# Sort keys made on TensorE, maxima by parts of a row, and a different split of tile 0 in a two-layer graph-attention kernel

## The chip, the cores and the metric

The kernel runs on one core of a Trainium2 chip. The metric is device microseconds of one launch, the median of three runs. The profile is one further execution, taken with the hardware profiler.

## What is computed

`x` is 8192 x 64, `adj` is an 8192 x 8192 matrix of int32 (0 or 1, about 0.02% ones, most of them in the first rows and columns). Two layers follow each other, cut here to what matters:

```python
h = maximum(layernorm(x), 0)
Wh = h @ W                                   # layer 0; layer 1 uses h itself
e = leaky_relu((Wh @ a1)[:, None] + (Wh @ a2)[None, :], 0.2)
attention = softmax(where(adj > 0, e, -9e15), axis=1)
x = x + elu(attention @ Wh)                  # layer 0
h = maximum(layernorm(x), 0)                 # layer 1: the same with other a's
x = x + relu(softmax(where(adj > 0, leaky(h@b1 + (h@b2).T), -9e15)) @ h)
```

## The kernel before, in words

`adj` (268 MB) is read once, as 64 tiles of 128 rows, each as two halves of 2 MB. The 8 tiles of the *head* are the first 1024 rows, which hold most edges; the 56 of the *tail* have few. For each tile the kernel makes a list of edges, and from then on works on edges alone, in *chunks* of 128 edges. `HEAD_UNITS` gives for each tile its *units*, pairs of (rounds, chunks); tile 0 has 24 chunks, tiles 1 to 7 have 8, 6, 6, 5, 5, 4, 4, a tail tile 2: 174 in all.

**Packing one tile** (step n works on tile n): SP loads the halves into one of two buffers, each load after the cast of tile n-2 has freed its half (L500). ACT casts a half with `Sign` (L728), adds up the row's degree, and for the first half first waits until the edges of tile n-2 are `counted`. PE adds the 16 bits of each of 512 words of a row in PSUM with 16 matmuls (`words_of`, L1447). DVE (`take`) makes the sort keys from PSUM and a word number (L960), and takes the largest eight per round with `max` (L966) and `match_replace` (L970). Tile 0 has 16 rounds, tiles 1 to 3 have 3, all others 2. Then it splits the found words into bits, level by level (L987 to L993; 5 levels for tile 0, 4 in the head, 3 in the tail), ranks the bits (L1003, L1006), counts them, and compares with the degree (L1031).

**Turning ranks into a list** belongs to step n+1: PE sums where each row's edges start (L1456), DVE copies that (L1050) and writes for each unit a matrix of places (L1060), PE multiplies it with the values, 8 x rounds x chunks small matmuls for a unit (`pack_edges`, L1468), and DVE reads the indices from `edges_ps` (L1041, L1043). There is one `place` buffer, so a unit's places wait for the matmuls of the unit before.

**Attention on the list:** POOL gathers each chunk's rows of the table by indirect DMA (L599 in layer 0, L609 in layer 1), DVE makes masks (L1074), PE spreads scores (L1491, L1493), ACT makes slopes (L752), DVE the scores (L1089) and the shift (L1106), ACT the exponentials (L740), PE turns (L1505) and sums (L1516) through a copy by ACT (L761), in *segments* or groups of 4 chunks. These stages lag behind the packing by fixed numbers of steps (`MASK, SCORE, TOP, ATTEND`, plus `LATE = 2`). Steps 30 and 40 (`CATCH_UP`) do two of these windows instead of one. Residual, next layernorm and next table follow in pairs of tiles.

Each engine's order is written out by hand in its `step(n)`. On ACT it is cast of the first half, exponentials of an older tile, cast of the second half, slopes and copies. On DVE the pieces of `others(n)` are slipped in between the dependent instructions of `take(n)`, one at each call of `c(...)`. The column sums of the table (L1238) stand ahead of `take` in step 6 as one DVE instruction, and the table is made on PE and ACT between steps 0 and 1. At the end of layer 0, `judge` raises a flag if any tile held more edges than its units have room for; then a dense version of both layers runs instead. Otherwise layer 1 starts with POOL's gathers.

```python
dve.wait_ge(packs, cur.p * 2 + 2)                                    # L958
c(V.scalar_tensor_tensor(out=keys[:, :], in0=packed[cur.par][:, :],  # L960
  scalar=float(WORDS), in1=word_no[:, :], op0=ALU.mult, op1=ALU.add))
```

Of the kernel before, what the change touches and what calls it, by code (L numbers as in the profile page):

```python
# [6 lines left out]
F16 = mybir.dt.float16  # L7
# [8 lines left out]
P = 128  # L16
# [5 lines left out]
BITS = 16  # L22
# [13 lines left out]
    [(2, 16), (2, 4), (4, 2), (8, 1), (3, 1)], [(3, 8)], [(3, 6)], [(3, 6)],  # L36
    [(2, 5)], [(2, 5)], [(2, 4)], [(2, 4)],
# [4 lines left out]
LEVELS0, LEVELS_HEAD, LEVELS_TAIL = 5, 4, 3  # L42
# [37 lines left out]
def word_rounds_of(p):  # L80

    return sum(r for r, _ in (units_of(p)[:-1] if p == WIDE else units_of(p)))


def take_steps(p):

    rounds, units, levels = word_rounds_of(p), len(units_of(p)), levels_of(p)
    best = 2 * units_of(p)[-1][0] - 1
    return 2 * rounds + 5 + 3 * levels - 2 + 1 + best + 5 + units + (units > 1)
# [102 lines left out]
def gat_kernel(nc, x_d, adj_d, w_d, a0_d, a1_d, out_d):  # L192
# [12 lines left out]
    W0 = word_rounds_of(WIDE)  # L205
    BELOW = max((levels_of(t) - (t == WIDE)) * 8 * word_rounds_of(t) for t in range(NT))
# [11 lines left out]
    with ctx:  # L218
# [14 lines left out]
        signs = [sb(f"signs{b}", [P, HALF], F16) for b in range(2)]  # L233
# [10 lines left out]
        weights = sb("weights", [P, BITS * P], F16)  # L244
# [3 lines left out]
        word_no = sb("word_no", [P, WORDS])  # L248
# [3 lines left out]
        eps = sb("eps", [P, 1])  # L252


        keys = sb("keys", [P, WORDS])
        kept = sb("kept", [P, WORDS])
        found = sb("found", [P, 8 * W0])
        found_i = sb("found_i", [P, 8 * W0], I32)
        word_of = sb("word_of", [P, 8 * W0], I32)
        bits_i = sb("bits_i", [P, 8 * W0], I32)  # L260
        bits = sb("bits", [P, 8 * W0])
        top_bit = sb("top_bit", [P, 8 * W0])
# [6 lines left out]
        degree = [sb(f"degree{b}", [P, 2]) for b in range(2)]  # L269
        total = sb("total", [P, 1])  # L270
        place = sb("place", [P, KMAX + EMAX], F16)
# [77 lines left out]
        pool_1, pool_2, h_summed = sem("pool_sum_step"), sem("pool_x_step"), sem("h_summed")  # L349
        dve_v, dots_made, act_r = sem("dve_var_step"), sem("dots_made"), sem("act_root_step")  # L350
# [52 lines left out]
        dve_consts = 1 + room_runs + BITS + 1  # L403
# [45 lines left out]
        def rows_dma(eng, to_dram, ap_d, ap3, s):  # L449

            for part, view in ((slice(0, HEAD), head_of(ap_d)), (slice(HEAD, NT), tail_of(ap_d))):
                a, b = (view, ap3[:, part, :]) if to_dram else (ap3[:, part, :], view)
                eng.dma_start(a, b).then_inc(s, 16)

# [119 lines left out]
        def _(pool):  # L574
            G = nc.gpsimd

            def make_consts():
# [8 lines left out]
                G.iota(word_no[:, :], [[1, WORDS]], base=-OFFSET, channel_multiplier=0,  # L586
# [68 lines left out]

            make_consts()
            for n in range(steps_until(RESIDUAL + 1)):
# [13 lines left out]
        def _(act):  # L671
# [47 lines left out]
            def cast(cur, h):  # L719
                act.wait_ge(adj_in[cur.par][h], cur.pair * 16 + 16)  # L720
                if h == 0 and cur.p >= 2:

                    act.wait_ge(counted, cur.p - 1)
                if cur.p >= 1:
# [4 lines left out]
                             accum_out=degree[cur.par][:, h:h + 1]).then_inc(casts, 1)  # L729
# [123 lines left out]
            act.wait_ge(dve_c, 1)  # L853
# [37 lines left out]
        def _(dve):  # L891
            V = nc.vector

            def make_consts():
                c = Steps(dve, dve_c)
                c.inc(V.memset(eps[:, :], EPS))
                at = 0
# [4 lines left out]
                dve.wait_ge(consts, 8)  # L902
                for b in range(BITS):
                    c.inc(V.tensor_scalar(weights[:, b * P:(b + 1) * P], identity[:, :], float(1 << b),
# [47 lines left out]
            def take(cur, between):  # L952
# [3 lines left out]
                rounds = word_rounds_of(cur.p)  # L956
                n, levels = 8 * rounds, cur.levels
# [677 lines left out]
```

## Time and profile before

| | us |
|---|---|
| median of three runs (1139.02 to 1139.97) | 1139.95 |
| the profiled execution | 1140.95 |
| its span in the profile | 1139.1 |
| DVE busy | 759.5 |
| ACT busy | 724.5 |
| POOL busy | 455.8 |

The span leaves 1.85 us of the profiled execution outside. Busy shares are means over stages with different limits, so they are to be read stage by stage: up to about 320 us the head, to 848 us the tail's stream of `adj`, to 907 us the drain of layer 0, then layer 1.

### The profile page before, as it was taken

To read this page: it belongs to the slowest core of one execution; us is meant where nothing else is said; L and a number is where in the kernel's file an instruction comes from. 1 tells how busy PE (TensorE), PEld (TensorE's weight loads), DVE (VectorE), ACT (ScalarE), POOL (GpSimd) and SP (SyncE) were. 2 spreads that over 40 slices of the span, in tenths; PEclk is the share of its full clock that TensorE was granted. 3 is DMA by queue.
4 is the path that set the end of the run, shared out by engine and by line. 5 is a ranking of instruction groups with operands and counts; after the bars stand their busy time and mean duration, and the time that the engine had idled before them with its cause. 6 is when DMAs were issued, how large, how long until landed. Compare 5 with 4: busy or idle time off the path is not lost.

```text
span 1139.1 us, 21799 instructions
## 1 busy us (share of the span) xinstructions
PE 790.4 (69%) x6473; PEld 558.1 (49%) x6473; DVE 759.5 (67%) x4167; ACT 724.5 (64%) x1019; POOL 455.8 (40%) x616
## 2 busy tenths in 40 slices
PE   0895656677777777767776777777776166888676
PEld 0664435465444444434444444444444055777666
DVE  7761667535558777866777678777876753466765
ACT  4441442566678898868887888889884322455444
POOL 1000672202132433423424244343343477777773
PEclk9855766797788888868887888888885555977876
DMA  8549694567799999979998999999960022222221
GB/s 352 241 101 196 179 313 161 165 227 271 272 346 405 415 406 419 419 307 378 398 417 343 375 399 420 420 414 417 419 271 15 18 27 33 28 42 41 41 37 36
DMA packets 51416, 290.01 MB, mean 255 GB/s; under 512 B 27296, under 2 KB 29216, under 8 KB 34784
## 3 DMA queue, kind: packets, MB, share of 16 engines
q1 hardware_dynamic: 31936, 274.85, 60.1%
q0 software_dynamic: 11136, 11.60, 7.5%
q10 hardware_dynamic: 8224, 2.13, 2.5%
q8 instruction: 54, 0.88, 0.3%
q14 instruction: 66, 0.54, 0.1%
HBM read 282.20 MB, written 6.36 MB: 253 GB/s over the span
## 4 chain that ended last, share of the span: by engine, by line
POOL 15%; PE 12%; DVE 10%; issue 10%; ACT 6%; DMA 2%; DVEq 0%; POOLq 0%; ACTq 0%
POOL adj L609 14%; PE packed L1447 8%; ACT signs L728 5%; DVE keys L960 2%; DMA adj<-in_adj 2%; PE edges_ps L1468 1%; PE sum_ps L1516 1%; DVE found L966 1%; DVE kept L970 1%; DVE place L1060 1%; DVE ranked L1003 0%; DVE stats L1148 0%; PE s_ps L1491 0%; DVE lower L1006 0%; DVE top_bit L991 0%
## 5 line engine op out<-in xcount | busy, mean ns | idle before, releaser
L728 ACT ACTIVATE signs<-adj 128x4096 f16<-128x4096 int32 x128 | 461.4, 3605 | 60.3 <-DVE missed L1031 56.6
L1447 PE MATMUL packed<-signs,weights 128*128 128x512 f16 x1024 | 336.9, 491 | 73.0 <-ACT signs L728 72.0
L599 POOL DMA_INDIRECT rows<-table,index_all x174 | 167.4, 962 | 303.5 <-DVE index_all L1041 146.8
L1447 PEld LDWEIGHTS packed<-signs,weights 128*128 128x128 f16 x1024 | 117.1, 122 | 237.9 <-issue 102.7
L609 POOL DMA_INDIRECT adj<-table,index_all x174 | 165.2, 949 | 61.7 <-issue 61.7
L1468 PE MATMUL edges_ps<-values,place 128*128 128x3 f16 x3032 | 90.0, 166 | 131.6 <-DVE place L1060 116.1
L1468 PEld LDWEIGHTS edges_ps<-values,place 128*128 128x128 f16 x3032 | 83.9, 99 | 137.5 <-DVE place L1060 121.8
L960 DVE SCALAR_TENSOR_TENSOR keys<-packed,word_no 128x512 f32<-128x512 f32 x64 | 44.2, 691 | 156.5 <-PE packed L1447 156.5
L740 ACT ACTIVATE scores<-scores,shift 128x256 f32<-128x256 f32 (+4 forms) x126 | 69.4, 550 | 89.5 <-DVE shift L1106 89.3
L641 POOL TENSOR_SCALAR pair_b<-pair_b 128x128 f32<-128x128 f32 x32 | 17.3, 541 | 236.7 <-ACT pair_b L781 236.5
L1491 PE MATMUL s_ps<-identity,adj 128*128 128x128 f32 x234 | 63.9, 396 | 41.6 <-DMA adj<-table,index_all 39.9
L1491 PEld LDWEIGHTS s_ps<-identity,rows 128*128 128x128 f32 x348 | 77.6, 255 | 23.9 <-issue 13.6
L752 ACT ACTIVATE agg<-s_ps,s_slope 128x256 f32<-128x256 f32 (+2 forms) x74 | 37.2, 503 | 76.7 <-issue 50.3
L1491 PE MATMUL s_ps<-identity,rows 128*128 128x128 f32 x348 | 82.2, 358 | 3.0 <-DVE top L1089 2.3
L1074 DVE TENSOR_SCALAR mask<-edge_no,target_all 128x128 bf16<-128x128 int16 x348 | 77.2, 273 | 4.3 <-PE s_ps L1493 2.9
L1493 PE MATMUL s_ps<-masked_identity,mask 128*128 128x128 bf16 x291 | 75.2, 258 | 0.0
L1491 PEld LDWEIGHTS s_ps<-identity,adj 128*128 128x128 f32 x234 | 49.1, 260 | 50.6 <-DMA adj<-table,index_all 47.0
L1516 PE MATMUL sum_ps<-rows,probsT 128*128 128x64 f32 x348 | 66.7, 337 | 10.2 <-DVE acc L1122 8.0
L752 ACT ACTIVATE slope<-s_ps,s_slope 128x256 f32<-128x256 f32 (+2 forms) x50 | 25.1, 503 | 64.1 <-issue 39.1
L1516 PEld LDWEIGHTS sum_ps<-rows,probsT 128*128 128x128 f32 x348 | 57.7, 242 | 13.0 <-issue 9.1
L761 ACT COPY probsT<-turned_ps 128x256 f32<-128x256 f32 (+1 forms) x111 | 45.0, 405 | 18.2 <-PE turned_ps L1505 16.0
L966 DVE MAX8 found<-keys 128x8 f32<-128x512 f32 x74 | 51.4, 695 | 6.4
(165 smaller groups left out, 1531.6 us busy)
## 6 DMA issues: line engine op xcount, KB each, us to landing
adj<-in_adj SPq DMA_DIRECT2D x128, 2048.0 KB, 11.9
rows<-table,index_all POOLq DMA_INDIRECT x174, 6.4
adj<-table,index_all POOLq DMA_INDIRECT x174, 2.6
table<-table SPq DMA_DIRECT2D x32, 65.0 KB, 11.2
out<-x_all SPq DMA_DIRECT2D x16, 128.0 KB, 1.8
table<-table ACTq DMA_DIRECT2D x1, 1820.0 KB, 38.1
x_all<-in_x SPq DMA_DIRECT2D x1, 1792.0 KB, 7.6
table<-table ACTq DMA_DIRECT2D x1, 260.0 KB, 5.6
```

The costliest lines, as they stand in the source:

```text
L599: G.indirect_dma_start(chunk_rows(L, cur, c), None, table_d[L.n], bass.IndirectOffsetOnAxis(ap=col(index_all, cur.chunk + c), axis=0)).the ...
L609: G.indirect_dma_start(chunk_rows(L, s.tile, c), None, table_d[L.n], bass.IndirectOffsetOnAxis(ap=col(index_all, s.tile.chunk + c), axis=0 ...
L728: A.activation(signs[h][:, :], adj[cur.par][:, h * HALF:(h + 1) * HALF], ACT.Sign, accum_out=degree[cur.par][:, h:h + 1]).then_inc(casts, 1)
L740: A.activation(sc, sc, ACT.Exp, bias=shift[t.par][:, :], accum_out=den[:, t.den:t.den + 1]).then_inc(L.probs, 1)
L960: c(V.scalar_tensor_tensor(out=keys[:, :], in0=packed[cur.par][:, :], scalar=float(WORDS), in1=word_no[:, :], op0=ALU.mult, op1=ALU.add))
L966: c(V.max(best, src[:, :]))
L1074: last = V.tensor_scalar(masks[g % MASKS][:, c * P:(c + 1) * P], edge_no[:, KMAX + 1:KMAX + 1 + P], col(target_all, t.chunk + c0 + c), Non ...
L1447: last = T.matmul(packed[cur.par][:, :], weights[:, bit * P:(bit + 1) * P], signs[h][:, b * WORDS:(b + 1) * WORDS], start=(bit == 0), stop ...
L1468: last = T.matmul(edges_ps[:, at:at + 3], place[:, src:src + P], values[t.par][:, 3 * (slot + k):3 * (slot + k) + 3], start=(k == 0), stop ...
L1491: T.matmul(out, chunk_rows(L, t, c0 + c)[:, D:D + 1].to_broadcast((P, P)), identity[:, :], start=True, stop=False)
L1493: last = T.matmul(out, masks[g % MASKS][:, c * P:(c + 1) * P], masked_identity[:, :], start=False, stop=True)
L1516: last = T.matmul(sum_buffer(L, t)[:, 0:D], probs_buffer(t, k)[:, (c % 4) * P:(c % 4 + 1) * P], chunk_rows(L, t, c)[:, 0:D], start=(c == 0 ...
```

## The change

1. *Keys.* The cast has a bias of -0.5, so signs are +1 and -1 in BF16; a first matmul (`weights` bit 0 with `word_row`) is issued ahead of the cast's wait, and 16 more give the finished key. The multiplication of L960 is gone. The `counted` wait moves from ACT's cast to PE. 
2. *Parts.* `max` reads the keys in PSUM directly, with strides: the words with even and with odd numbers (2 parts), or every fourth (4 parts). The copies to be replaced are in `kept`. Pieces of `others(n)` begin only after the last round.
3. *Units and levels.* Chunks: tile 0 19 instead of 24, tile 3 5 instead of 6, tile 5 4 instead of 5: 167 in all. Levels 3 in the whole head but tile 0.
4. *Tile 0 over two steps.* Step 1 packs its first unit, step 2 the other four; `place` has two buffers, and odd tiles' edges go to `starts_ps`.
5. *Column sums* on POOL, as a tree of additions right after the constants. The degree check moves to `judge`, and `counted` is raised before the last three instructions of `take`.

Units, levels and parts:

```diff
 HEAD_UNITS = [
-    [(2, 16), (2, 4), (4, 2), (8, 1), (3, 1)], [(3, 8)], [(3, 6)], [(3, 6)],
-    [(2, 5)], [(2, 5)], [(2, 4)], [(2, 4)],
+    [(2, 8), (6, 1), (2, 8), (6, 1), (3, 1)], [(3, 8)], [(3, 6)], [(3, 5)],
+    [(2, 5)], [(2, 4)], [(2, 4)], [(2, 4)],
 ]
...
-LEVELS0, LEVELS_HEAD, LEVELS_TAIL = 5, 4, 3
+
+HEAD_PARTS = [(2, 8), (2, 2), (2, 2), (2, 2), (4, 1), (4, 1), (4, 1), (4, 1)]
+TAIL_PARTS = (2, 1)
+
+LEVELS0, LEVELS_HEAD, LEVELS_TAIL = 5, 3, 3
```

POOL:

```diff
+            def sum_columns(B):
+
+                c = Steps(pool, pool_h)
+                half = agg[:, SZ // 2:SZ]
+                pool.wait_ge(B.rows, NT // 4)
+                n = NT // 2
+                c(G.tensor_tensor(by_tile(half), table3[:, 0:n, 0:D], table3[:, n:NT, 0:D], ALU.add))
+                while n > 2:
+                    n //= 2
+                    c(G.tensor_tensor(half[:, 0:n * D], half[:, 0:n * D], half[:, n * D:2 * n * D], ALU.add))
+                G.tensor_tensor(h_sum[:, 0:D], half[:, 0:D], half[:, D:2 * D], ALU.add).then_inc(B.summed, 1)
+
             make_consts()
+            sum_columns(first_table)
```

ACT:

```diff
             def cast(cur, h):
                 act.wait_ge(adj_in[cur.par][h], cur.pair * 16 + 16)
-                if h == 0 and cur.p >= 2:
-
-                    act.wait_ge(counted, cur.p - 1)
```

DVE, in `take`, `others`, `place_of` and `step`:

```diff
-                c(V.scalar_tensor_tensor(out=keys[:, :], in0=packed[cur.par][:, :], scalar=float(WORDS),
-                                         in1=word_no[:, :], op0=ALU.mult, op1=ALU.add))
-                src = keys
+                keys = packed[cur.par][:, :].rearrange("p (w s) -> p s w", s=parts)
+                left = kept[:, :].rearrange("p (s w) -> p s w", s=parts)
                 for r in range(rounds):
-                    best = found[:, 8 * r:8 * r + 8]
-                    gate(dve)
-                    c(V.max(best, src[:, :]))
+                    src = left if r else keys
+                    best = [found[:, 8 * (rounds * k + r):8 * (rounds * k + r) + 8] for k in range(parts)]
+                    for k in range(parts):
+                        gate(dve)
+                        c.inc(V.max(best[k], src[:, k, :]))
+                    c.wait()
                     if r < rounds - 1:
-                        gate(dve)
-                        dst = kept if src is keys else keys
-                        c(V.match_replace(dst[:, :], best, src[:, :], USED))
-                        src = dst
+                        for k in range(parts):
+                            gate(dve)
+                            c.inc(V.match_replace(left[:, k, :], best[k], src[:, k, :], USED))
+                        c.wait()
+                next(between, None)
...
                 c.wait()
+                dve.sem_inc(counted, 1)
...
+                if t2 and t2.wide:
+                    yield from place_of(t2, LATER_UNITS)
+                if t1:
+                    yield from first_of(t1)
+                    yield from place_of(t1, FIRST_UNITS if t1.wide else range(len(t1.units)))
...
+                for u in units:
+                    r, chunks = cur.units[u]
+                    if cur.unit + u >= 2:
+
+                        dve.wait_ge(edged, cur.unit + u - 1)
...
-                if n == LATE + SCORE - 1:
-                    sum_columns(first_table)
```

PE, in `words_of`, `starts` and `step`:

```diff
+                if h == 0:
+                    if cur.p >= 2:
+
+                        pe.wait_ge(counted, cur.p - 1)
+                    T.matmul(packed[cur.par][:, :], weights[:, 0:P], word_row[:, :], start=True, stop=False)
                 pe.wait_ge(casts, cur.p * 2 + (h + 1))
...
                 pe.wait_ge(counted, t.p + 1)
+                if t.p >= 2 and t.par == 0:
+
+                    pe.wait_ge(targeted, t.p)
...
                     words_of(cur, 1)
+                if t2 and t2.wide:
+                    pack_edges(t2, LATER_UNITS)
                 if t1:
                     starts(t1)
-                    pack_edges(t1)
+                    pack_edges(t1, FIRST_UNITS if t1.wide else range(len(t1.units)))
```

## Rows read from the trace of the kernel before

**Rows 1.** Stretches: busy us (instructions) of PE, PEld, DVE, ACT, POOL; clock, DMA share, GB/s.

```profile
120.00:320.00 200.00, 136.96 (x1469) 98.44 (x1469) 112.77 (x531) 105.30 (x91) 67.97 (x78) 0.74 0.71 238
320.00:848.00 528.00, 390.41 (x3048) 236.91 (x3047) 399.53 (x2480) 449.06 (x526) 191.63 (x302) 0.81 0.97 393
848.00:907.00 59.00, 26.19 (x195) 19.03 (x195) 41.20 (x271) 25.82 (x66) 25.23 (x48) 0.60 0.08 16
907.00:1139.00 232.00, 167.71 (x1046) 151.77 (x1046) 134.65 (x679) 99.78 (x277) 165.20 (x174) 0.73 0.23 35
```

**Rows 2.** Chain of waits (SP, ACT): us in total, times, longest.

```profile
SPq L500 <- ACT signs L728: 771.5, 124, 33.8
...
ACT signs L728 <- DVE missed L1031: 56.6, 4, 30.5
```

**Rows 3.** Timeline of DVE, tiles 1 to 5: start, us, line [idle before <- releaser].

```profile
83.50 0.69 DVE L960 SCALAR_TENSOR_TENSOR keys<-packed,word_no 128x512 f32<-128x512 f32 x1 [8.09 <-PE packed L1447]
...
136.18 0.68 DVE L960 SCALAR_TENSOR_TENSOR keys<-packed,word_no 128x512 f32<-128x512 f32 x1
...
167.51 7.82 DVE L1238 TENSOR_REDUCE h_sum<-table 128x64 f32<-128x4096 f32 x1
175.25 0.68 DVE L960 SCALAR_TENSOR_TENSOR keys<-packed,word_no 128x512 f32<-128x512 f32 x1
```

**Rows 4.** Timeline of PE, the same stretch and tile 0.

```profile
103.01 0.72 PE L1468 MATMUL edges_ps<-values,place 128*128 128x3 f16 x21 [9.04 <-issue]
...
138.14 4.12 PE L1468 MATMUL edges_ps<-values,place 128*128 128x3 f16 x144 [1.24 <-DVE place L1060]
142.11 5.81 PE L1447 MATMUL packed<-signs,weights 128*128 128x512 f16 x16
...
160.68 0.27 PE L1468 MATMUL edges_ps<-values,place 128*128 128x3 f16 x4 [3.51 <-issue]
...
195.64 0.74 PE L1491 MATMUL s_ps<-identity,rows 128*128 128x128 f32 x2
```

**Rows 5.** Timeline of ACT: the copy ahead of the cast of tile 14, and later casts.

```profile
320.12 0.27 ACT L761 COPY probsT<-turned_ps 128x128 f32<-128x128 f32 x1 [3.98 <-PE turned_ps L1505]
...
492.66 3.60 ACT L728 ACTIVATE signs<-adj 128x4096 f16<-128x4096 int32 x1
...
505.85 3.60 ACT L728 ACTIVATE signs<-adj 128x4096 f16<-128x4096 int32 x1
...
697.24 3.60 ACT L728 ACTIVATE signs<-adj 128x4096 f16<-128x4096 int32 x1
...
717.93 3.60 ACT L728 ACTIVATE signs<-adj 128x4096 f16<-128x4096 int32 x1
...
847.74 3.62 ACT L728 ACTIVATE signs<-adj 128x4096 f16<-128x4096 int32 x1 [0.97 <-DMA adj<-in_adj]
```

**Rows 6.** DMA issues of adj, 660 to 700, then 780 to 820: median us to landing.

```profile
adj<-in_adj SPq DMA_DIRECT2D x7, 2048.0 KB, 11.9
adj<-in_adj SPq DMA_DIRECT2D x8, 2048.0 KB, 16.0
```

**Rows 7.** A group of DVE by shape: count, busy us, mean ns, idle before.

```profile
L966 DVE MAX8 found<-keys 128x8 f32<-128x512 f32 x74 | 51.4, 695 | 6.4
```

**Rows 8.** Timeline of DVE: a short maximum, two strided reads of PSUM.

```profile
113.42 0.21 DVE L1041 TENSOR_REDUCE index_all<-edges_ps 128x24 uint32<-128x48 f32 x1 [0.82 <-PE edges_ps L1468]
...
148.16 0.26 DVE L1003 MAX8 ranked<-lower 128x8 f32<-128x96 f32 x1
...
852.20 0.15 DVE L1041 TENSOR_REDUCE index_all<-edges_ps 128x2 uint32<-128x4 f32 x1
```

**Rows 9.** Timeline of POOL: its first gather, and an addition of two operands.

```profile
117.36 1.13 POOL L599 DMA_INDIRECT rows<-table,index_all  x1 [112.80 <-DMA table<-table]
...
264.24 0.46 POOL L633 TENSOR_TENSOR pair_a<-pair_a,pair_b 128x128 f32<-128x128 f32 x1 [0.18 <-POOL pair_b L628]
```

**Rows 10.** Gathers of layer 1, one line: ns min/median/max, first and last start.

```profile
L609 POOL DMA_INDIRECT adj<-table,index_all x174: 940/944/1112, 907.1 to 1124.0; - x174
```

More of the change, by code:

```diff
@@ L77, in segments_of, with parts_of, words_of_row, ranked_rounds_of @@
     return [(c, min(SEG, n - c)) for c in range(0, n, SEG)]
-def word_rounds_of(p):
-    return sum(r for r, _ in (units_of(p)[:-1] if p == WIDE else units_of(p)))
+def parts_of(p):
+    t = ORDER[p]
+    return HEAD_PARTS[t] if t < HEAD else TAIL_PARTS
+def words_of_row(p):
+    parts, rounds = parts_of(p)
+    return 8 * parts * rounds
+def ranked_rounds_of(p):
+    return units_of(p)[-1][0]
 def take_steps(p):
-    rounds, units, levels = word_rounds_of(p), len(units_of(p)), levels_of(p)
-    best = 2 * units_of(p)[-1][0] - 1
-    return 2 * rounds + 5 + 3 * levels - 2 + 1 + best + 5 + units + (units > 1)
+    (parts, rounds), units, levels = parts_of(p), len(units_of(p)), levels_of(p)
+    return (parts * (2 * rounds - 1) + 5 + 3 * levels - 2 + 1 + 2 * ranked_rounds_of(p) - 1 + 5 + units
+            + (units > 1))
 class Tile:
@@ L453, in rows_dma, with edges_at @@
                 eng.dma_start(a, b).then_inc(s, 16)
+        def edges_at(tile, c, n=1):
+            at = 64 + 3 * c
+            return (edges_ps, starts_ps)[tile.par][:, at:at + 3 * n]
         def scores_of(tile):
@@ L1216, in others @@
                         yield from score(L, w.back(TOP))
-                if Window(n).back(1):
-                    yield from index_of(Window(n).back(1))
+                if t2 and t2.wide:
+                    yield from index_of(t2)
+                if t1 and not t1.wide:
+                    yield from index_of(t1)
                 for w in windows:
@@ L1457, in starts, with pack_edges @@
                          stop=True).then_inc(summed, 1)
-            def pack_edges(t):
-                slot, chunk = 0, 0
-                for u, (r, chunks) in enumerate(t.units):
+            def pack_edges(t, units):
+                for u in units:
+                    r, chunks = t.units[u]
+                    slot, chunk = (sum(at[j] for at in t.units[:u]) for j in range(2))
                     pe.wait_ge(placed, t.unit + (u + 1))
                     for c in range(chunks):
-                        at = 3 * (chunk + c)
                         for k in range(8 * r):
-                            src = 8 * r - k + c * P
-                            last = T.matmul(edges_ps[:, at:at + 3], place[:, src:src + P],
-                                            values[t.par][:, 3 * (slot + k):3 * (slot + k) + 3],
-                                            start=(k == 0), stop=(k == 8 * r - 1))
+                            src, v = 8 * r - k + c * P, 3 * (8 * slot + k)
+                            last = T.matmul(edges_at(t, chunk + c), place[(t.unit + u) % 2][:, src:src + P],
+                                            values[t.par][:, v:v + 3], start=(k == 0), stop=(k == 8 * r - 1))
                     last.then_inc(edged, 1)
-                    slot += 8 * r
-                    chunk += chunks
             def spread_s2(L, t, k):
```

98 lines of the change are left out of this document (50 added, 48 removed).

## The prediction

> **What bounds the kernel now.** I read the stretches first, then the chain of waits, then the timelines of DVE, PE and ACT at the seams. The reader is to see four stages with different limits [rows 1]. From 120 to 320 us no engine is full (DVE 113 of 200 us, ACT 105) and the DMA share is 0.71: steps wait for each other. From 320 to 848 us the DMA share is 0.97. From 848 to 907 us layer 0 drains. From 907 us POOL is busy 165 of 232 us, in gathers alone.
>
> SP waited 771.5 us for casts, so loads follow the casts, and ACT's casts waited 56.6 us in only 4 places for DVE's count [rows 2]. These four are in the head. There `take` of tiles 1 and 2 fills 83.50 to 136.18, tiles 3 and 4 fill 136.18 to 167.51, then DVE sums columns for 7.82 us, and tile 5 starts at 175.25 [rows 3]. Inside `take` DVE also waits for the small matmuls of the tile before. PE ran 144 of them in 4.12 us (28.6 ns each) and the 16 packing matmuls in 5.81 us, and stood still for 9.04 us and 3.51 us with no releaser but "issue" [rows 4].
>
> In the stream a pair of tiles takes 20.69 us (697.24 to 717.93), 10.35 a tile, and the cast after the doubled step 30 is 13.19 us behind the one before it, where 20.69/4 = 5.2 is the mean [rows 5]. In the undisturbed steps no cast waits for its data, yet a load issued at 660 to 700 lands after 11.9 us, and one at 780 to 820 after 16.0 [rows 6]. So two limits lie side by side: a loop of the engines at 10.35, and loads that fall behind by 4.1 us in 120 us (11.6 tiles), 0.35 a tile. I read this as DMA sustaining about 10.70 us a tile, with a queue that hid it to the last cast, the first to wait for data (0.97 us) [rows 5].
>
> **Prices.** The maximum of 512 words costs 0.695 [rows 7], that of 96 costs 0.26 [rows 8]; `match_replace` passes over the same words and I price it alike. The line between gives 0.43 for 256. It reads PSUM with a stride, which no row shows for `max`; but L1041 reads `edges_ps` with a stride, 0.21 for 48 elements and 0.15 for 4, 1.4 ns an element [rows 8]. Bounds for 256: 0.43 and, adding 256 x 1.4 to 0.15, 0.51; the worst strided row is the column sum, 7.82/4096 = 1.9 ns [rows 3], so 0.65. I take 0.43, as the PSUM row is nearer and small. The Trainium skill ("SBUF — State Buffer", Door 1: The DMA port swizzle) says that PSUM has lines of 8 bytes and that access with gaps is markedly slower for matmuls. It would put the price at the upper end; the strided PSUM row does not bear it out. Neither 0.51 nor 0.65 changes the sum below by more than 1 us.
>
> **The change, part by part.**
> *Steps 1 and 2.* Tile 1 no longer waits for all of tile 0's list, but step 2 packs four units of tile 0 and tile 1. Pieces start only after the rounds, so PE's small matmuls begin about 3.9 us into a step with 3 rounds before: two rounds by parts are 4 maxima and 2 replacements, about 3.0 us with their gaps, then the copy and places, 0.9. Chain: 3.9 + 128 x 0.0286 = 3.7 + packing of tile 2 6.2 (17 matmuls for 16) + tile 2's own rounds and first place 3.5 + 248 x 0.0286 = 7.1 + starts, copy, places 1.6 + 192 x 0.0286 = 5.5 + packing of tile 3 6.2 = 37.7. The issue stall may vanish (0) or come back (9.0); the instruction stream is the same length there and the table's store still runs, so I take 9.0: 46.7 against 52.7, **-6.0**.
> *Steps 3 and 4.* PE: 3.9 + 4.1 + 6.2 = 14.2, and with four short maxima and 5 chunks 2.0 + 3.4 + 6.2 = 11.6, plus the stall of 3.5 (bounds 0 and 3.5, taken whole for the same reason): 29.3 against 31.3, **-2.0**. DVE, rid of key, one round and one level, is then 1 to 2 us ahead of PE: the next thing late is PE.
> *Column sums.* **-7.8** from DVE. On POOL they are 4096 element additions a row. POOL's 128 cost 0.46, and its first gather came at 117.36, held by the store of the table [rows 9]: at most 32 x 0.46 = 14.7 us, begun before tile 1's key at 83.50 [rows 3], done by 98: nothing, unless it lasts over 33 us. The Trainium skill ("SBUF — State Buffer", Who interferes with whom) has POOL's reads contend with DVE instructions of two SBUF inputs. At worst the few in `take` of tile 1 stretch, under 2 us and off PE's chain.
> *Rest of the head, steps 5 to 13.* One segment fewer in tile 0: a chunk's spread is at most 0.74 [rows 4] and half that at the higher clock, so 1.5 to 3.0 for four, 2.2 taken, and its turn and sum a little less, 1.5. A chunk fewer in tiles 3 and 5 gives 1.0 by the same row, places 0.2 earlier in seven steps 1.4: together 6.1. Step 13 had a second group of tile 5; ACT waited 3.98 us for it and copied it at 320.12, right ahead of the cast of tile 14 at 320.3 [rows 5]. With 4 chunks it is gone: 4.6. **-10.7**. The cast of tile 14 is then at 320.3 - 26.5.
> *ACT's wait moved to PE.* The casts run ahead, but PE waited there anyway: nothing by itself. Queued behind PE's new waits are the key's first matmul, and for even tiles the starts; both were released a step earlier.
> *Stream.* The path from the packed words to the shift loses key, one maximum and one replacement (3 x 0.69, less what `place` and the mask hid of it) and gains two maxima (0.9): 1.1, the loop falls to about 9.2. Then loads pace it. From the cast of tile 14 to that of tile 63 it took 847.74 - 320.3 = 527.4 for 49 tiles. With the loop no longer the limit, the queue is full at steps 30 and 40, and covers their delays. From tile 20 on, 43 tiles x 10.70 = 460 against 471, and 1 us before: **-12**. Bounds: 0 (its present mean, 10.76) and -20 (49 x 10.35).
> *PE's 17th matmul* stands ahead of a wait: nothing in the stream; without that cover 64 x 0.36 = 23 us.
> *Drain.* The last `take` is about 2.5 shorter, `judge` has four instructions more (0.5): **-2**.
> *Layer 1.* 173 intervals in 216.9 us, 1.254 each, without a larger gap [rows 10]. Seven fewer: **-8.8** (bounds -8 and -9.5).
>
> **Sum:** 6.0 + 2.0 + 7.8 + 10.7 + 12 + 2 + 8.8 = 49.3. Against the profiled execution's 1140.95 (1 us over the median, the span being 1139.1) this gives 1091.7; I say 1091.
>
> **Rivals.**
> 1. *The stream gives nothing*: the delays of steps 30 and 40 stay, or DMA's mean is 10.76 whatever the queue. For it: 0.97 DMA share already. 1091 + 12 = 1103.
> 2. *The head gives half*: `take`'s pieces come later, and wherever PE waits for a place, it now waits through the rounds. For it: PE is next in line in steps 3 and 4. 26.5/2 less: 1104.
> 3. *The stalls go and loads are faster than I think*: without the 9.0 and 3.5, and with the stream at 10.35 (8 us more), 1091 - 20 = 1071. For it: the queue's growth is inferred from medians of landing times.
> 4. *Slower: strided maxima.* In 56 tail steps two maxima of 256 stand on the loop. Slack is 10.70 - 9.2 = 1.5 us a step, and the rest of the change is worth 49. It decides from 49/49 + 1.5 = 2.5 us more per step on, 1.7 us a maximum or 6.6 ns an element. At 2.0 us each: 3.1 - 1.5 = 1.6 x 49 = 80, 1091 + 80 = 1171. Against it: the strided reads at 1.4 and 1.9 ns [rows 3, 8]. The rule of the Trainium skill on PSUM lines ("SBUF — State Buffer", Door 1: The DMA port swizzle) is the one that points this way; the trace so far does not agree with it for VectorE's reads.
> 5. *The change doesn't do what it says*: if a row has more words in one part, or a tile more edges, than there is now room for, the dense path runs. `adj` would be read twice more, 537 MB at 393 GB/s [rows 1], over 1.3 ms added. The trace does not show the counts; the tail's half of 8 words a part is ample for some 2 edges a row.
> 6. *Parts cancel* to no change, 1140: only if head and stream both give nothing and layer 1 loses its 8.8 elsewhere.
>
> **How the numbers follow.** Forecast 0.46, rival 1 0.20, rival 2 0.12, rival 3 0.16, rival 4 0.03, rival 5 0.01, rival 6 0.02. A measurement of this kernel tells a difference of about 0.2% from none. Faster 0.94, same 0.02, slower 0.04. Own range of the forecast 1080 to 1102 (stalls half gone, stream half). The range reaches from rival 3 with layer 1 at its best, 1067, to rivals 1 and 2 in part together, 1113.
>
> **What would show it.** Tile 3's first maximum near 130 us, tile 5's near 160; the cast of tile 14 near 294; a maximum of 256 at 0.43; casts of the stream waiting for adj, landing near 17 us throughout, and no hole in DMA at steps 30 and 40; the last cast pair near 809; gathers of layer 1 as 167 at 1.25. The forecast is wrong if casts of the stream still wait for the shift, if PE's stalls grow, or if maxima from PSUM cost over 1 us.

## The result, and the profile after

The changed kernel takes 1081.62 us (median of 4 runs, 1079.65 to 1085.85), the one before 1139.49 on the same chip (4 runs, 1137.61 to 1139.97). The ratio is 0.948, interval 0.945 to 0.952: 58 us less, where 49 were forecast. The profiled execution took 1081.1 us, its span is 1079.4; against the span of 1139.1 before, that is 59.7.

The stretches of the changed kernel, with the columns of [rows 1]: the head from 100 us to the cast of tile 14, the stream, the drain of layer 0, layer 1.

```profile
100.00:284.00 184.00, 131.27 (x1600) 95.49 (x1612) 74.21 (x464) 102.12 (x89) 63.54 (x73) 0.76 0.76 274
284.00:794.00 510.00, 367.39 (x3070) 230.78 (x3117) 312.97 (x2280) 454.40 (x520) 189.56 (x300) 0.86 1.00 409
794.00:850.00 56.00, 27.50 (x209) 20.01 (x208) 36.37 (x257) 29.79 (x70) 26.34 (x50) 0.64 0.10 25
850.00:1079.00 229.00, 160.53 (x1006) 145.25 (x1006) 135.20 (x692) 97.43 (x275) 158.81 (x167) 0.73 0.21 35
```

The stream's DMA share rose from 0.97 to 1.00. The same is seen in the chain that ended last: in its second half it runs from a load of `adj`, 17.2 to 17.6 us from issue to landing, to a cast, and from there to the load that this cast set free. Start, length and what it is:

```profile
696.53 17.23 DMA adj<-in_adj
713.90 3.31 ACT signs L762
717.73 17.37 DMA adj<-in_adj
```

Groups of ACT, with busy time, mean ns, and the idle time before them by releaser. The casts now wait for `adj` (26.0 us, 1.6 before), and the wait of `probs` for DVE's `shift` is down to 28.2 (89.3 before); 18.3 of it still fall in the stream. A cast has become 0.1 us longer than the 3.60 of [rows 5].

```profile
L762 ACT ACTIVATE signs<-adj,minus_half 128x4096 bf16<-128x4096 int32 x128 | 473.6, 3701 | 68.3 <-DMA adj<-in_adj 26.0 <-PE packed L1497 23.7 <-issue 18.5
L774 ACT ACTIVATE scores<-scores,shift 128x256 f32<-128x256 f32 (+4 forms) x126 | 68.5, 544 | 28.3 <-DVE shift L1144 28.2
```

Timeline of DVE: the first maxima of tiles 1 to 5, and in the second line the second round of tile 1, which reads SBUF; to be laid beside [rows 3]. Tile 3 starts 10.1 us earlier than before, tile 5 21.8.

```profile
84.98 0.77 DVE L1002 MAX8 found<-packed 128x8 f32<-128x256 f32 x2 [22.11 <-PE packed L1497]
...
86.92 0.76 DVE L1002 MAX8 found<-kept 128x8 f32<-128x256 f32 x2
...
98.70 0.76 DVE L1002 MAX8 found<-packed 128x8 f32<-128x256 f32 x2 [4.08 <-PE packed L1497]
...
126.12 0.76 DVE L1002 MAX8 found<-packed 128x8 f32<-128x256 f32 x2 [2.01 <-PE packed L1497]
...
142.94 0.89 DVE L1002 MAX8 found<-packed 128x8 f32<-128x128 f32 x4 [0.64 <-PE packed L1497]
...
153.44 0.89 DVE L1002 MAX8 found<-packed 128x8 f32<-128x128 f32 x4 [0.76 <-PE packed L1497]
```

Timeline of PE in steps 1 and 2, beside [rows 4]. PE waits 4.05 and 3.19 us for DVE's `place`, which comes after the rounds. The stall of 9.04 with no releaser but "issue" is now 1.06 + 2.26 + 1.44 = 4.8, and the packing 5.3 to 5.4.

```profile
89.01 3.91 PE L1521 MATMUL edges_ps<-values,place 128*128 128x3 f16 x128 [4.05 <-DVE place L1098]
93.16 5.40 PE L1497 MATMUL packed<-signs,weights 128*128 128x512 bf16 x16 [0.24 <-issue]
...
101.75 2.41 PE L1521 MATMUL edges_ps<-values,place 128*128 128x3 f16 x88 [3.19 <-DVE place L1098]
...
105.22 3.66 PE L1521 MATMUL edges_ps<-values,place 128*128 128x3 f16 x128 [1.06 <-issue]
...
111.14 1.02 PE L1521 MATMUL edges_ps<-values,place 128*128 128x3 f16 x32 [2.26 <-issue]
...
117.61 2.83 PE L1521 MATMUL starts_ps<-values,place 128*128 128x3 f16 x98 [1.44 <-issue]
```

Timeline of POOL, beside [rows 9]: the column sums take 10 us and are done at 89.7. The first gather comes 9.7 us later than before. The second line is the gathers of layer 1, as in [rows 10].

```profile
79.54 4.55 POOL L686 TENSOR_TENSOR agg<-table 128x2048 f32<-128x2048 f32 x1 [75.84 <-ACT table L747]
84.17 5.09 POOL L689 TENSOR_TENSOR agg<-agg 128x1024 f32<-128x1024 f32 x4
89.34 0.35 POOL L690 TENSOR_TENSOR h_sum<-agg 128x64 f32<-128x64 f32 x1
127.10 1.13 POOL L623 DMA_INDIRECT rows<-table,index_all  x1 [37.41 <-DMA table<-table]
```

```profile
L633 POOL DMA_INDIRECT adj<-table,index_all x167: 940/944/1092, 855.2 to 1063.7; - x167
```

Seams of the two traces, in us (M is the first maximum of a tile, or its key before; C its first cast; G the gathers of layer 1):

| | before | after | stretch, gain | forecast |
|---|---|---|---|---|
| M1 | 83.50 | 84.98 | to M1: -1.5 | 0 |
| M3 | 136.18 | 126.12 | M1 to M3: 11.5 | 6.0 |
| M5 | 175.25 | 153.44 | M3 to M5: 11.8 | 2.0 + 7.8 |
| C14 | 320.31 | 283.67 | M5 to C14: 14.8 | 10.7 |
| C63 | 847.74 | 798.98 | C14 to C63: 12.1 | 12 |
| G first | 907.1 | 855.2 | C63 to G: 3.1 | 2 |
| G last | 1124.0 | 1063.7 | G: 8.5 | 8.8 |

The last gather to the end takes 0.7 more, so the sum is 59.6, which but for rounding is the 59.7 of the spans.

### The profile page after: what moved, and what is told of

The parts are those of the page before. It is cut to its first block and busy times, and to the rows that moved or that the text cites. A ratio compares the mean times of both kernels' runs of the same rounds, so it can differ in the third digit from the quotient of the medians.

```text
span 1079.4 us, 21059 instructions
## 1 busy us (share of the span) xinstructions
PE 746.6 (69%) x6254; PEld 533.8 (49%) x6317; DVE 617.2 (57%) x3888; ACT 731.6 (68%) x1011; POOL 450.8 (42%) x608
## 5 line engine op out<-in xcount | busy, mean ns | idle before, releaser
L762 ACT ACTIVATE signs<-adj,minus_half 128x4096 bf16<-128x4096 int32 x128 | 473.6, 3701 | 68.3 <-DMA adj<-in_adj 26.0
L1497 PE MATMUL packed<-signs,weights 128*128 128x512 bf16 x1024 | 313.6, 463 | 86.0 <-ACT signs L762 81.3
L1497 PEld LDWEIGHTS packed<-signs,weights 128*128 128x128 bf16 x1024 | 111.1, 114 | 236.8 <-ACT signs L762 95.3
L1002 DVE MAX8 found<-packed 128x8 f32<-128x256 f32 (+1 forms) x136 | 49.6, 408 | 264.9 <-PE packed L1497 264.8
L665 POOL TENSOR_SCALAR pair_b<-pair_b 128x128 f32<-128x128 f32 x32 | 17.3, 541 | 232.4 <-ACT pair_b L815 232.3
L1521 PE MATMUL edges_ps<-values,place 128*128 128x3 f16 x1560 | 46.0, 165 | 65.1 <-DVE place L1098 59.0
L774 ACT ACTIVATE scores<-scores,shift 128x256 f32<-128x256 f32 (+4 forms) x126 | 68.5, 544 | 28.3 <-DVE shift L1144 28.2
L786 ACT ACTIVATE agg<-s_ps,s_slope 128x256 f32<-128x256 f32 (+3 forms) x72 | 36.0, 500 | 63.4 <-issue 52.2
L1521 PEld LDWEIGHTS edges_ps<-values,place 128*128 128x128 f16 x1560 | 42.9, 99 | 68.5 <-DVE place L1098 62.1
L1521 PE MATMUL starts_ps<-values,place 128*128 128x3 f16 x1336 | 39.4, 165 | 51.5 <-DVE place L1098 50.1
L1566 PE MATMUL sum_ps<-rows,probsT 128*128 128x64 f32 x334 | 59.6, 318 | 11.5 <-DVE acc L1160 9.1
L1521 PEld LDWEIGHTS starts_ps<-values,place 128*128 128x128 f16 x1336 | 36.6, 98 | 54.2 <-DVE place L1098 52.7
L1566 PEld LDWEIGHTS sum_ps<-rows,probsT 128*128 128x128 f32 x334 | 51.3, 225 | 14.3 <-issue 10.1
## 6 DMA issues: line engine op xcount, KB each, us to landing
table<-table ACTq DMA_DIRECT2D x1, 1820.0 KB, 46.9
```

The source lines that it names most:

```text
L762: A.activation(signs[h][:, :], adj[cur.par][:, h * HALF:(h + 1) * HALF], ACT.Sign, bias=minus_half[:, :], accum_out=col(degree_all, 2 * cu ...
L774: A.activation(sc, sc, ACT.Exp, bias=shift[t.par][:, :], accum_out=den[:, t.den:t.den + 1]).then_inc(L.probs, 1)
L786: A.activation(slopes_of[g % 3][:, 0:n * P], s2_buffer(L, g)[:, 0:n * P], ACT.Relu, bias=col(s1_slope[L.n], t.id), scale=RISE).then_inc(L. ...
L1002: c.inc(V.max(best[k], src[:, k, :]))
L1497: last = T.matmul(packed[cur.par][:, :], weights[:, bit * P:(bit + 1) * P], signs[h][:, b * WORDS:(b + 1) * WORDS], start=False, stop=(bit ...
L1521: last = T.matmul(edges_at(t, chunk + c), place[(t.unit + u) % 2][:, src:src + P], values[t.par][:, v:v + 3], start=(k == 0), stop=(k == 8 ...
```

## The experiments

Every kernel ran beside the one before; ratios are to that, with their interval. A difference between two kernels is told from their traces' seams, and each trace is one execution, so a seam carries noise. From M1 to M3 the changed kernel and two that differ only in later steps took 41.1, 43.9 (`thin_after`) and 44.0 (`tiles35_chunks`), as the first issue stall of step 2 was 1.06, 2.92 and 3.70. So 3 us in that stretch prove nothing. At C14 the noise is larger. Up to there `thin_after` is the changed kernel and `thin_before` the one before, but for loads that are already shorter. The cast of tile 14 in the changed kernel and in `thin_after`, then in the kernel before and in `thin_before`:

```profile
283.67 3.72 ACT L762 ACTIVATE signs<-adj,minus_half 128x4096 bf16<-128x4096 int32 x1
```

```profile
291.62 3.72 ACT L762 ACTIVATE signs<-adj,minus_half 128x4096 bf16<-128x4096 int32 x1
```

```profile
320.31 3.62 ACT L728 ACTIVATE signs<-adj 128x4096 f16<-128x4096 int32 x1
```

```profile
326.10 3.62 ACT L728 ACTIVATE signs<-adj 128x4096 f16<-128x4096 int32 x1
```

That is 8.0 and 5.8 us between equal heads. So a single C14 that differs by less than 8 us proves nothing, and a delay at C14 is given below twice, against the changed kernel and, in brackets, against `thin_after`.

### What paces the stream: fewer bytes

In both kernels, from tile 14 on (`thin_after`, `thin_before`):

```diff
-                        cols = slice(h * HALF, (h + 1) * HALF)
+                        cols = slice(h * HALF, h * HALF + (HALF if cur.p < 14 else HALF * 3 // 4))
```

The last quarter of each half of `adj` isn't loaded; every instruction stays, on old data.

> The changed kernel with three quarters of each half of adj loaded from tile 14 on (the last quarter keeps the words of an older tile, so later lists are of mixed rows). Theory, loads pace the changed stream at 10.66 us a tile: with a quarter less to load, casts never wait for adj and the pace falls to that of the engines' loop, 9.8 to 10.1 by the catching-up steps behind step 31; 49 tiles give 25 to 35 us less, 1047 to 1057. Rival, the loop of the engines paces it: the pace stays 10.6 and the time 1078 to 1084.

> The kernel before with the same cut of the loads (the last quarter of each half left out from tile 14 on). Theory, its stream runs at the pace of the loop of the engines, 10.35 us a tile, with delays at the doubled steps that loads can't help: at most 5 us less, 1134 to 1140. Rival, it was paced by loads: the stream falls by the same 25 to 35 us as in the changed kernel or more, 1105 to 1115.

Measured: with a quarter of the bytes gone the kernel before stays where it was (ratio 1.001, 0.998 to 1.004; C14 to C63 525.3 us, 527.4 with all bytes), and the changed one gains (0.932, 0.927 to 0.937; 489.0, against 515.3). So loads set nothing in the stream before, and they do after: of the 38.4 us that the engines' loop gave (527.4 to 489.0), 12.1 could be used. Windows 300:440 of `thin_after`, then of `thin_before`, columns as above:

```profile
300.00:440.00 140.00, 105.16 (x929) 66.69 (x942) 90.45 (x646) 134.12 (x152) 55.91 (x90) 0.89 0.93 331
```

```profile
300.00:440.00 140.00, 105.57 (x810) 65.34 (x811) 98.54 (x587) 116.54 (x132) 46.31 (x74) 0.80 0.82 288
```

ACT is busy 134 of 140 us in the first: it has no room left either. The loop took 9.6 to 9.7 a tile in the undisturbed steps, not the 9.2 of the prediction. The time of `thin_after`, 1064.4, lies above the 1047 to 1057 expected of it: its stream fell by 26.3 us, as expected, but its head was 8 us longer.

### The halves of the row

First all tiles in one part (`whole_row`: `HEAD_PARTS = [(1, 16), (1, 3), ...]`, `TAIL_PARTS = (1, 2)`, the units unchanged, tile 0 with 19 chunks).

> The changed kernel with one part a row: maxima over all 512 words straight from PSUM, 16, 3 and 2 rounds, each followed by a replacement, pieces still after the last round. Theory: in a tail step two maxima of 0.7 and a replacement of 0.75 with gaps, 2.4 us, stand where 0.93 stood, and the loop grows from about 9.9 to 11.3 us, over the 10.66 of the loads: 49 x 0.65 = 32 us more in the stream and 5 to 8 in the head, 1117 to 1125. Rival, the stream is bound by loads with slack enough to hide it: 1087 to 1092. A maximum of 512 from PSUM should take 0.70 as from SBUF.

It took 16313 us, the dense path. The likely reason is that with one part the first 16 slots of tile 0 hold more edges than their unit's 8 chunks have room for; no run shows the counts. That says nothing of the price of the halves. It does give the price of rival 5, which had only the reading of `adj` in it (over 1.3 ms) and is 15.2 ms. The next kernel, `parts_one`, keeps tile 0 in two parts:

```diff
-HEAD_PARTS = [(2, 8), (2, 2), (2, 2), (2, 2), (4, 1), (4, 1), (4, 1), (4, 1)]
-TAIL_PARTS = (2, 1)
+HEAD_PARTS = [(2, 8), (1, 3), (1, 3), (1, 3), (1, 2), (1, 2), (1, 2), (1, 2)]
+TAIL_PARTS = (1, 2)
```

> The changed kernel with the maxima taken over whole rows again: one part for tiles 1 to 63 (3 rounds in tiles 1 to 3, 2 in the others), tile 0 still in two parts of 8 rounds, since with one part its first 16 edges a row do not fit its chunks. In a tail step three passes over 512 words (3 x 0.70 = 2.1 us) stand in place of two of 256 (2 x 0.41 = 0.8): 1.3 us more on the path from the packed words to the shift. Theory 1 (this path is what the loop of the engines waits for; with fewer bytes it ran at 9.7 a tile): the loop becomes 9.7 + 1.3 = 11.0, over the 10.5 at which loads go, and 49 tiles lose about 25 us; with 5 in the head the time is 1.026 times that of the changed kernel, 0.973 of the one before. Rival (with ScalarE busy 134 of 140 us the loop at 9.7 is ScalarE's, and the path to the shift alone is before's 10.35 less the key's 0.7 = 9.65): the stream loses nothing or under 5 us, only the head 3 to 8; the time is 0.952 to 0.960 of the one before.

Measured: 1170.7 us, ratio 1.022 (1.017 to 1.028), slower than the kernel before. Both theories were too low. C14 comes 26.9 us (18.9) later than in the changed kernel, and C14 to C63 takes 577.1 instead of 515.3, 1.26 more a tile. Timelines of `parts_one`, DVE and then PE, over one step:

```profile
485.96 0.70 DVE L1002 MAX8 found<-packed 128x8 f32<-128x512 f32 x1 [2.34 <-PE packed L1497]
...
488.81 0.29 DVE L1098 TENSOR_SCALAR place<-edge_no,first_all 128x272 f16<-128x272 int16 x1
```

```profile
489.16 0.98 PE L1521 MATMUL starts_ps<-values,place 128*128 128x3 f16 x32 [3.23 <-DVE place L1098]
...
500.13 1.04 PE L1521 MATMUL edges_ps<-values,place 128*128 128x3 f16 x32 [3.22 <-DVE place L1098]
```

The same places in the changed kernel:

```profile
483.53 0.76 DVE L1002 MAX8 found<-packed 128x8 f32<-128x256 f32 x2 [3.07 <-PE packed L1497]
...
484.69 0.29 DVE L1098 TENSOR_SCALAR place<-edge_no,first_all 128x272 f16<-128x272 int16 x1
```

```profile
485.04 0.96 PE L1521 MATMUL starts_ps<-values,place 128*128 128x3 f16 x32 [1.53 <-DVE place L1098]
```

Here is the loop. `place` follows the rounds: 488.81 - 485.96 = 2.85 us after the first maximum with whole rows, 484.69 - 483.53 = 1.16 with halves. PE stands for `place` (3.23 or 1.53), its 32 small matmuls go ahead of the next tile's packing, and that frees the next maximum: 500.13 - 489.16 = 10.97 a tile here, over what loads need. Over the undisturbed steps of the stream the mean is 11.5 a tile, 1.9 more than the 9.6 of the loop in `thin_after`, and 1.7 of that is `place` coming later. The kernel before put `place` between the rounds, DVE and then PE:

```profile
488.13 0.69 DVE L960 SCALAR_TENSOR_TENSOR keys<-packed,word_no 128x512 f32<-128x512 f32 x1 [3.51 <-PE packed L1447]
...
489.58 0.27 DVE L1060 TENSOR_SCALAR place<-edge_no,first_all 128x272 f16<-128x272 int16 x1
```

```profile
489.91 0.96 PE L1468 MATMUL edges_ps<-values,place 128*128 128x3 f16 x32 [1.70 <-DVE place L1060]
```

That is 1.45 after the key, and PE stood 1.70 for it. The change moves the pieces behind the rounds, and with halved rounds this costs nothing that shows; whole rows with the pieces between them weren't run in the changed kernel.

### The pieces between the rounds again

`early_pieces` puts them back, with the halves:

```diff
+                    next(between, None)
                     c.wait()
...
+                        next(between, None)
                         c.wait()
-                next(between, None)
```

> The changed kernel with one piece of the older tiles let in behind each set of maxima and each set of replacements, not only behind the last round. Theory: in steps 1 to 3 the place comes about 2 us earlier and PE waits that much less (PE stood 3.2 to 4.1 us waiting for it): tile 5's first maximum 4 to 6 us earlier; in the stream loads hide it, 1075 to 1079. Rival, the small matmuls are not on the chain: 1080 to 1083, or slower, where a piece that waits holds up the rounds.

Ratio 0.949 (0.944 to 0.954), against 0.948: no gain. Tile 2's first maximum came 2.7 us earlier (96.01), but tile 3's and tile 5's did not (126.43 and 153.44). With halves the place of the pieces is worth nothing that shows.

### Tile 0's and the head's chunks

`chunks_back` has the old number of chunks: 24 in tile 0 (12 in its first unit, 9 in its third), one more in tiles 3 and 5. Two more kernels do one of these alone (`tile0_chunks`, `tiles35_chunks`).

```diff
-    [(2, 8), (6, 1), (2, 8), (6, 1), (3, 1)], [(3, 8)], [(3, 6)], [(3, 5)],
-    [(2, 5)], [(2, 4)], [(2, 4)], [(2, 4)],
+    [(2, 12), (6, 1), (2, 9), (6, 1), (3, 1)], [(3, 8)], [(3, 6)], [(3, 6)],
+    [(2, 5)], [(2, 5)], [(2, 4)], [(2, 4)],
```

> The changed kernel with the old number of chunks: 24 in tile 0 as (2,12), (6,1), (2,9), (6,1), (3,1), 6 in tile 3, 5 in tile 5. Theory: gathers of layer 1 start to end 8.8 us longer; the cast of tile 14 10 to 12 us later (a segment of tile 0, 96 more small matmuls of 0.029 in its packing, the second group of tile 5); the stream unchanged: 1099 to 1103. Rival, chunks cost only in layer 1 as the head waits for something else: 1089 to 1092.

Ratio 0.978 (0.973 to 0.983), 1118.1 us: dearer than expected, as 1103 would be 0.968. C14 moves 30.3 us (22.3), to 313.95, not some 11. The two parts:

> The changed kernel with 24 chunks for tile 0 again instead of 19 (12 in its first unit, 9 in its third), tiles 3 and 5 as changed. With chunks back for tile 0 and for tiles 3 and 5 together the time was 0.978 of the one before, against 0.948: 8.8 us of it in layer 1, 30 us by the cast of tile 14. Theory 1 (tile 0's chunks make the head: more of them are placed in steps 1 and 2, and a sixth segment is spread, masked and scored in one step): the cast of tile 14 comes 20 to 27 us later than in the changed kernel, layer 1 takes 6.3 more, the time is 0.971 to 0.977. Rival (it is the second group of tile 5, for which ScalarE waits right ahead of the cast of tile 14): cast 14 only 4 to 8 later, 0.958 to 0.961.

> The changed kernel with one chunk more in tiles 3 and 5 (6 and 5 again), tile 0 as changed. Theory 1 (the head is made by tile 0): the cast of tile 14 2 to 6 us later, of it 4 or so in the wait for tile 5's second group, layer 1 2.5 more, the time 0.952 to 0.956 of the one before. Rival (the second groups make it): cast 14 15 to 25 later, 0.963 to 0.971.

Tile 0 alone: ratio 0.971 (0.966 to 0.976), C14 24.0 (16.0) later. Tiles 3 and 5 alone: 0.956 (0.951 to 0.961), C14 11.5 (3.6) later, of which 3.1 had come before any of their chunks (M3) and 3.8 is ACT's wait for tile 5's second group, as in [rows 5]. The two add up to 35.5 where both together gave 30.3, which is within the noise above. Theory 1 holds for both by their ratios; the rivals' (0.958 to 0.961 and 0.963 to 0.971) lie outside the intervals. But the reason given for tile 0's price was wrong in its main part. Timeline of PE in `tile0_chunks`:

```profile
174.79 0.80 PE L1541 MATMUL s_ps<-identity,rows 128*128 128x128 f32 x2 [10.38 <-DMA rows<-table,index_all]
```

PE stood 10.4 us for rows that POOL had yet to gather: the first segment of tile 0 waits until all its chunks are gathered. Gathers leave POOL one every 1.25 us and begin when the table's store has landed: 117.36 to 123.29 in four traces of the kernel before and its variants, 127.10 to 131.90 in the changed kernel and all its variants that split tile 0. PE spread the first segment at 174.79 and not at 160.19 as in the changed kernel, 14.6 us later: 4.6 for a later first gather (131.67), 6.3 for five more of them, and some 4 by which the last took longer to land. With 19 chunks PE hardly waits for `rows` (0.3 us). So this wait is POOL's queue, 1.25 a chunk, behind a late store.

The wait is not the whole price. Step 5, from tile 5's first maximum to tile 6's, took 22.9 us against 10.7; step 6 took 28.3 against 21.6. In step 6 PE spread the other 20 chunks of tile 0 from 183.61 on in 12.3 us, with a stop of 1.53 for `top`, where the changed kernel spread 15 from 167.57 on in 7.4. So PE's spread has a part too. The rest of the 24.0 (16.0) us wasn't traced.

### Tile 0 in one step

`tile0_one_step` places all of tile 0 in step 1, as before (the reading of its indices moves with it, not shown):

```diff
-FIRST_UNITS, LATER_UNITS = range(0, 1), range(1, len(HEAD_UNITS[0]))
+FIRST_UNITS, LATER_UNITS = range(0, len(HEAD_UNITS[0])), range(0)
```

> The changed kernel with all five units of tile 0 packed in step 1. Theory: the small matmuls of the four later units (248 of 0.029 = 7.1 us, with their places and stalls about 12) then stand ahead of the packing of tile 2 and of tile 1's own list, as in the kernel before; but the same matmuls are on PE's chain in step 2 now, so PE's total stays the same. What is lost is the overlap of DVE's take of tile 1 with them: tile 3's first maximum 3 to 6 us later, 1085 to 1088. Rival, splitting only moves PE's work: within 1 us at tile 3, 1080 to 1083.

Ratio 0.954 (0.950 to 0.959), 1089.3 us, 1 us above what was expected. M1 to M3 takes 48.7 us, against the 41.1 to 44.0 above, so splitting tile 0 gives 4.7 to 7.6 there; C14 comes 8.6 (0.7) later. It also tells why the gathers start late. DMA in 80 to 117 us, first of the changed kernel, then of `tile0_one_step` (q10 carries the table's store, q1 `adj`):

```profile
q10 hardware_dynamic: 6468, 1.68, 66.9%
q1 hardware_dynamic: 453, 6.70, 49.8%
...
adj<-in_adj SPq DMA_DIRECT2D x4, 2048.0 KB, 20.8
table<-table ACTq DMA_DIRECT2D x1, 1820.0 KB, 46.9
```

```profile
q10 hardware_dynamic: 8035, 2.08, 79.7%
q1 hardware_dynamic: 288, 4.19, 35.3%
...
adj<-in_adj SPq DMA_DIRECT2D x2, 2048.0 KB, 24.8
table<-table ACTq DMA_DIRECT2D x1, 1820.0 KB, 39.5
```

With tile 0 in two steps tile 2 is packed earlier and so tile 3 is cast at 96.89 and not 117.48. So four loads of `adj` and not two are issued there, and move 6.70 MB beside the store instead of 4.19. The store lands after 46.9 us, not 39.5 (38.1 before), and the first gather starts at 127.10, not 120.22. All traces fall into these two groups: with two loads beside it the store took 38.1 to 42.3 us, with four 46.9 to 51.1. No run held the loads back with all else equal, so that the loads are the cause is the reading that fits, not one shown by itself.

### Column sums on DVE

`sums_on_dve` takes `sum_columns` out of POOL and calls DVE's again at its old place.

> The changed kernel with the column sums as one reduction on DVE ahead of step 6. Theory: 7.8 us on DVE in a step where PE is 1 to 2 us behind DVE: about 6 to 7.8 us later at tile 7's first maximum and at the end, 1087 to 1090. Rival, PE's chain hides it: 1080 to 1083.

Ratio 0.958 (0.953 to 0.962), 1094.3 us, above the 1087 to 1090 expected; C14 11.0 (3.0) later. The sum took 7.83 at 153.25, and from tile 4's first maximum to tile 5's it took 17.3 us instead of 10.5. The place of tile 0 and the instruction after it tell what the sums cost beside DVE: timeline of the changed kernel, with POOL adding, and then of `sums_on_dve`.

```profile
87.91 1.03 DVE L1098 TENSOR_SCALAR place<-edge_no,first_all 128x1040 f16<-128x1040 int16 x1
88.87 0.43 DVE L1013 TENSOR_SCALAR found_i<-found_i 128x32 int32<-128x32 int32 x1
```

```profile
88.67 0.49 DVE L1097 TENSOR_SCALAR place<-edge_no,first_all 128x1040 f16<-128x1040 int16 x1
89.08 0.17 DVE L1012 TENSOR_SCALAR found_i<-found_i 128x32 int32<-128x32 int32 x1
```

### Why a cast takes 3.70 us

The changed kernel's cast writes bf16 and has a tile as its bias. `bf16_before` gives the kernel before the type alone, `bias_before` the tile alone (zeros):

```diff
-        signs = [sb(f"signs{b}", [P, HALF], F16) for b in range(2)]
+        signs = [sb(f"signs{b}", [P, HALF], BF16) for b in range(2)]
```

> The kernel before with signs and weights in BF16 in place of FP16 (0, 1 and powers of two, the same values). It is to tell why a cast takes 3.70 us in the changed kernel and 3.60 before. Theory A, the operand of the bias or the accumulator's place costs it: casts stay at 3.60. Theory B, the output type: 3.70. The time stays within 0.3%.

```diff
-                             accum_out=degree[cur.par][:, h:h + 1]).then_inc(casts, 1)
+                             bias=zero[:, :], accum_out=degree[cur.par][:, h:h + 1]).then_inc(casts, 1)
```

> The kernel before with a tile of zeros as the cast's bias operand. In the changed kernel a cast of 4096 elements takes 3.70 us and not 3.60, and the output type alone did not do it. If the bias tile does it, the casts take 3.70 here; if it is where the changed kernel puts the accumulated sum or another neighbour, 3.60. The time stays within 0.3% of the one before either way, as loads and the loop of the engines are both at their limits or past them.

With bf16 the casts stay at 3.60 (3598/3602/3626 ns). With the bias tile (min, median, max of the line):

```profile
L729 ACT ACTIVATE signs<-adj,zero x128: 3692/3694/3715, 17.0 to 864.5; 128x4096 f16<-128x4096 int32 x128
```

So it is the bias operand. The Trainium skill ("ScalarE: Activation LUTs", What ACT_TABLE_LOAD costs) says that each pointer operand of an ACTIVATE adds some 93 ns; the trace agrees with 92. The time was expected within 0.3%; the one run took 1148.8 us, 0.4% over the median of before. From C14 to C63 it took 534.5 us instead of 527.4 (525.3 and 525.7 in `thin_before` and `bf16_before`): where the engines' loop is the limit, 2 x 0.09 a tile seems to show (9 us by the sum, 7 seen, in one execution). In the changed kernel, where loads pace the stream, it should not; no run took the tile out there.

## Why the prediction held, and where it didn't

The forecast case came true: 1091 was predicted, 1081.6 measured, inside the forecast's own range and near its lower end. What it has too little of is in the head: 36.6 us at C14 where 26.5 were forecast, though up to 8 of that can be noise. By its steps:

- **The stream** was right in its cause, and its sum (12.1 for 12) was right in part by luck. The pair `thin_before` and `thin_after` shows the cause: the engines' loop before, loads after. Three figures within it were off. The loop is 9.6 to 9.7 and not 9.2, without consequence under loads. The 43 tiles from tile 20 on took 465.5 us before (847.74 - 382.21), not the 471 written, which began at the cast before (376.90), and 456.0 after, 10.6 a tile; so this stretch gave 9.5, and tiles 14 to 20 the other 2.6. With 465.5 in place of 471 the prediction's own way of reckoning gives some 6 and not 12; a pace slightly under its 10.70 and the tiles before 20, to which it gave nothing, made up for it. And the full queue didn't cover steps 30 and 40: the seam from tile 30 to 31 fell only from 19.7 to 17.3 us, where 10.6 is the mean, and DMA's slices there show 350 and 343 GB/s among some 410 to 420.
- **Steps 1 and 2** are the term most mis-sized: 11.5 for 6.0 (8.7 by the slower M1 to M3 of `tiles35_chunks`). The issue stall was taken whole (9.0) and was 4.8, though between 1 and 4 us of this varies from run to run; the packing took 5.4 and not 6.2, twice; the rounds and place of tile 2 3.0 and not 3.5. The chain itself, term for term, is the one that ran. `tile0_one_step` shows that the split of tile 0 is worth 4.7 to 7.6 of it; the rest was not taken apart.
- **Steps 3 and 4 with the column sums**: 11.8 for 9.8. The sums cost 6.8 between two first maxima when put back, near the 7.8 of the forecast; by the ratio of the whole time they cost some 10. POOL was done at 89.7, well before any reader, as the bound of 14.7 had allowed for. The Trainium skill's rule that DVE and POOL contend ("SBUF — State Buffer", Who interferes with whom) shows in a few rows, the longest 1.03 against 0.49; the page names `tensor_scalar` in its two-port modes too as taking the shared port, and `place` is a `tensor_scalar`, not the instruction of two SBUF inputs that the prediction had cited. The prediction had this off PE's chain; the place of tile 0 lies on it, and half a microsecond is what it cost there.
- **The rest of the head** gave 14.8 for 10.7. Its price for a chunk of tile 0 was too small by far and had the wrong engine for its main part. The prediction saw the first gather held by the store [rows 9], but priced a chunk by PE's spread; in `tile0_chunks` the longest wait is for POOL's queue of gathers. The change itself made the store land some 10 us later, beside loads that start earlier, a collision that no step of the prediction had. Fewer chunks kept that from the path: putting them back costs 30.3 (22.3) of the 36.6 us that the head gained.
- **Rival 4**, the strided maxima, fell: two of 256 from PSUM take 0.77 us, a pair from SBUF with no stride 0.76 (tile 1's second round). The rule of the Trainium skill on PSUM's 8-byte lines ("SBUF — State Buffer", Door 1: The DMA port swizzle) speaks of matmuls; for these reads of VectorE the trace shows no penalty.
- **Rival 2**, that the pieces come later and PE waits through the rounds, has the right mechanism and was priced too small for whole rows: `parts_one` is the dearest variant, 0.074 in ratio, 84 us on the changed kernel, with the longer rounds and the wait together. It doesn't show in the change as made, since halves shorten the wait to 1.53 (1.70 before).
- **Drain and layer 1**: 3.1 for 2, and 8.5 for 8.8, at 1.256 a gather. The casts' 3.70 was not foreseen.

The parts don't add. Undone one at a time they cost 27 (halves), 30 (chunks), 11 (sums) and 9 us (tile 0's split) at C14, 77 in all, where the whole change gained 37; against `thin_after` they are 19, 22, 3 and 1, still 45 in all, where it gained 34 on `thin_before`. A part undone alone can thus uncover a wait that the whole change kept hidden, as the old chunks do with the later store. PE's key alone, the fourth level, ScalarE's wait put back, and the store of the table moved away from the loads weren't tried; that last is where the head could still give something. No variant beat the changed kernel.

## What to carry to other kernels

When an edit makes an early stage faster, list the transfers that will now start sooner and what small-packet transfer they run beside: here a table's store got 9 us longer, and with the old number of chunks PE then stood 10.4 us for the gathers behind it. Price an item on every engine on which it queues (1.25 us a gather, 0.74 at most a spread), not only on the one that first comes to mind. Before reading a few microseconds out of one trace, look how far two traces of equal code lie apart: 8 us here at the cast of tile 14. And to learn whether loads or engines pace a stream, cut a quarter of the bytes with every instruction kept, before and after: one kernel didn't move, the other gained 26 us.

## What was unexpected of the hardware

- A bias tile lengthens ScalarE's cast of 4096 elements from 3.60 to 3.70 us; the output type changes nothing.
- DVE's `tensor_scalar` on 1040 elements, int16 to f16, takes 1.03 us while POOL adds in SBUF and 0.49 without. One of the same size that began at 89.08, beside POOL's last short additions (`tile0_one_step`), took 0.48.
- The eight-wide maximum costs the same from PSUM with a stride of two as from SBUF without one: 0.77 and 0.76 us for two of 256.
- The table's store of 1820 KB in packets under 512 B takes 38.1 to 42.3 us with two loads of 2 MB issued in 80 to 117 us, and 46.9 to 51.1 with four.
